# A two-layer decoder on one core: half steps of the layer-1 stream, and an explicit count of them ahead of each front piece

### Which function is being tuned?

```python
x = _layernorm(x + _L0_attn_ref(x, ...))
x = _layernorm(x + _L0_xattn_ref(x, ctx_768, ctx_768, ...))
x = _layernorm(x + _L0_ffn_ref(x, ...))
x = _layernorm(x + _L1_attn_ref(x, ...))
x = _layernorm(x + _L1_xattn_ref(x, ctx_768, mask_BxS2_bk0, ...))
x = _layernorm(x + _L1_ffn_ref(x, ...))
# _L1_xattn_ref, for each of the 12 heads:
scores = einsum('bqhd,bkhd->bhqk', q, k) / sqrt(64)
attn = softmax(where(mask, -inf, scores))
out = einsum('bhqk,bkhd->bqhd', attn, v)        # then @ Wo.T + bo
```

### What was edited?

Every step of the stream yields twice, after its first half and at its end, on all four engines. On TensorE the first half is the maxima's matmuls and the scores (with the turn of the head before), the second the transposes and the values; on ScalarE and GpSimd all but small parts are in the first half; on VectorE the reductions of the maxima of whole parts are in the first, the rest in the second. The counts of pieces of sublayers 4 and 6 double. `weave` and its weights go; in their place stands a table with one number for each front piece: how many stream pieces come ahead of it. There are four tables: for batch 0, for batch 1, for the loop, and for the end. What the stream still has after the last front piece follows behind it.

```diff
-def weave(front, stream, weights, n_stream):
-    total, done, b = sum(weights), 0, 0
-    for w in weights:
-        while (2 * b + 1) * total <= (2 * done + w) * n_stream and b < n_stream:
-            next(stream)
-            b += 1
-        next(front)
-        done += w
-    while b < n_stream:
-        next(stream)
-        b += 1
...
-            def fronts(b, stream, n, *parts):
-                weave(chain(*(part(k, b.plus(-2) if k == 5 else b) for k in parts)), stream, weights(*parts), n)
+            def fronts(b, stream, ahead, *parts):
+                for k in parts:
+                    front = part(k, b.plus(-2) if k == 5 else b)
+                    for n in ahead[k]:
+                        for _ in range(n):
+                            next(stream)
+                        next(front)
+                for _ in stream:
+                    pass
...
-            fronts(b0, part(8, b0), PIECES[8], 0, 1, 2, 3)
+            fronts(b0, part(8, b0), AHEAD[0], 0, 1, 2, 3)
...
-            fronts(b1, chain(part(7, b0), part(4, b0)), PIECES[7] + PIECES[4], 0, 1, 2, 3)
+            fronts(b1, chain(part(7, b0), part(4, b0)), AHEAD[1], 0, 1, 2, 3)
...
-                    stream = chain(part(6, b.plus(-2)), part(4, b.plus(-1)))
-                    fronts(b, stream, PIECES[6], 0)
-                    fronts(b, stream, IN_X0, 1)
-                    fronts(b, stream, PIECES[4] - IN_X0, 5, 2, 3)
+                    fronts(b, chain(part(6, b.plus(-2)), part(4, b.plus(-1))), AHEAD[2], 0, 1, 5, 2, 3)
...
-            stream = chain(part(6, last.plus(-1)), part(4, last))
-            for _ in range(PIECES[6] + IN_X0):
-                next(stream)
-            fronts(last.plus(1), stream, PIECES[4] - IN_X0, 5)
+            fronts(last.plus(1), chain(part(6, last.plus(-1)), part(4, last)), AHEAD[3], 5)
...
-        PIECES = [..., CUT * NPAIR, 2 + FFN + NORM,
-                  (XH - CUT) * NPAIR, 10, LOADING + 2 * XH + 4, 2 + NORM]
+        PIECES = [..., 2 * CUT * NPAIR, 2 + FFN + NORM,
+                  2 * (XH - CUT) * NPAIR, 10, LOADING + 2 * XH + 4, 2 + NORM]
+        AHEAD = [
+            {0: [0, 0, 0, 0, 0, 1, 0, 0, 0, 0, 0, 0, 0, 0, 0, 0, 0, 1, 0, 1, 0, 0, 0, 1, 0, 0, 2, 1, 0, 0, 0, 0, 0],
...
+            {0: [0, 1, 0, 0, 2, 0, 0, 0, 0, 0, 0, 1, 0, 0, 0, 1, 0, 1, 0, 1, 3, 1, 0, 0, 4, 2, 0, 0, 0, 3, 1, 1, 0],
...
+            {0: [0, 2, 0, 1, 3, 1, 0, 1, 1, 2, 1, 2, 1, 0, 0, 3, 0, 0, 2, 2, 4, 1, 2, 1, 5, 1, 2, 1, 0, 0, 0, 2, 0],
+             1: [2, 0, 4, 3, 0, 1, 0, 1, 5, 3, 2, 0, 0, 0, 0, 1, 1, 0, 0, 1, 1, 0, 0],
+             5: [1, 4, 1, 2, 2, 2, 0, 0, 0, 1],
+             2: [2, 1, 0, 3, 3, 0, 2, 3, 3, 0, 0, 1, 5, 2, 0, 2, 0, 2, 2, 2, 3, 0, 2, 1, 1, 0, 4, 1, 2, 1, 0, 0, 2, 0, 2],
+             3: [4, 2, 2, 0, 0, 0, 0, 1, 1, 0, 0, 1, 1, 0, 0, 3, 0, 1, 1, 1, 1, 2, 2, 1, 5, 2, 2, 2, 0, 0, 1, 0, 1]},
+            {5: [80, 1, 3, 4, 13, 7, 44, 8, 0, 8]},
+        ]
...
 # TensorE, cross_steps
                             turn(b.plus(-1), XH - 1, n)
+                        yield
                         if joins and p == 4:
...
 # ScalarE, cross_steps
                         exps(b, 1, h, p)
+                        yield
                         if not b.known(0) and 5 <= NPAIR * h + p < 5 + NORM:
...
 # GpSimd, cross_steps
                     sub(xp_l[0:k_, n % 3, 0:w], ...).then_inc(xa_l[1].sem, 1)
+                    yield
                     if not b.known(0) and 5 <= n < 5 + NORM:
...
 # VectorE, cross_steps
                                 reduce_part(bn, hn, q)
+                        yield
                         bn, hn = b.next_head(h + 1)
```

More of the change, by code:

```diff
@@ L93, in next_head @@
         return (None, None) if self.known(NB - 1) else (self.plus(1), h - XH)
-def weave(front, stream, weights, n_stream):
-    total, done, b = sum(weights), 0, 0
-    for w in weights:
-        while (2 * b + 1) * total <= (2 * done + w) * n_stream and b < n_stream:
-            next(stream)
-            b += 1
-        next(front)
-        done += w
-    while b < n_stream:
-        next(stream)
-        b += 1
-def spans(n, *runs):
-    out = [w for count, w in runs[:-1] for _ in range(count)]
-    return out + [runs[-1][1]] * (n - len(out))
 def chain(*parts):
@@ L517, in part @@
                 return counted(sublayer(n, b), PIECES[n])
-            def weights(*parts):
-                return [w for n in parts for w in spans(PIECES[n], *WEIGHT[n])]
-            def fronts(b, stream, n, *parts):
-                weave(chain(*(part(k, b.plus(-2) if k == 5 else b) for k in parts)), stream, weights(*parts), n)
+            def fronts(b, stream, ahead, *parts):
[7 more added lines that the diff above has]
+                    pass
             def alone(*parts):
@@ L552, in decoder_kernel @@
         NORM = 6
-        SELF = [[(1, 40), (1, 10), (2, 44), (1, 25), (2, 25), (3, 20), (3, 34), (1, 18), (2, 16), (1, 8), (1, 20), (3, 51), (3, 30), (1, 50), (2, 45), (1, 65), (4, 40), (0, 36)], [(1, 40), (1, 34), (2, 40), (1, 25), (2, 25), (3, 20), (3, 20), (1, 20), (2, 13), (1, 60), (1, 20), (3, 30), (3, 30), (1, 56), (2, 50), (1, 50), (4, 40), (0, 40)]]
-        WEIGHT = [SELF[0], [(1, 60), (1, 60), (4, 30), (1, 30), (1, 30), (7, 12), (1, 18), (1, 30), (0, 30)], [(1, 54), (1, 54), (5, 54), (1, 50), (4, 47), (8, 40), (8, 40), (1, 45), (0, 47)], SELF[1], None, [(1, 24), (1, 33), (2, 30), (0, 30)]]
         CUT = 9
-        IN_X0 = 13
         QUOTIENTS = 2
@@ L563, in decoder_kernel @@
         ROUTING = 5
-        PIECES = [SA + QUOTIENTS + NORM, 17 + NORM, EC + 4 + ROUTING + EC // 4 + NORM, SA + QUOTIENTS + NORM, CUT * NPAIR, 2 + FFN + NORM,
-                  (XH - CUT) * NPAIR, 10, LOADING + 2 * XH + 4, 2 + NORM]
+        PIECES = [SA + QUOTIENTS + NORM, 17 + NORM, EC + 4 + ROUTING + EC // 4 + NORM, SA + QUOTIENTS + NORM, 2 * CUT * NPAIR, 2 + FFN + NORM,
+                  2 * (XH - CUT) * NPAIR, 10, LOADING + 2 * XH + 4, 2 + NORM]
+        AHEAD = [
[14 rows of a table added]
+        ]
         TOTAL = XH * NPAIR
```

### Where does the old version spend its time?

How to read it: one execution, slowest core, us unless ns; L and a number is a source line. 1 busy time by engine, 2 the same in 40 slices (tenths; PEclk the granted TensorE clock), 3 DMA queues, 4 the chain that set the end, 5 groups by cost and what they waited for, 6 DMA issues and landing times.

```text
span 2068.3 us, 50292 instructions
## 1 busy us (share of the span) xinstructions
PE 1809.4 (87%) x19768; PEld 1388.0 (67%) x19768; DVE 1192.5 (58%) x3121; ACT 904.1 (44%) x1883; POOL 1012.5 (49%) x1088
## 2 busy tenths in 40 slices
PE   5677879899899989889898998989989888989997
PEld 2443567667676677666776676866767667767885
DVE  5354466654775557744675546755567545664553
ACT  2522344444444444445444454444544444444443
POOL 2402454556435563356635474455633566346664
PEclk6575699988999998998999998999989999899998
DMA  6100000001000010000100010000100000000000
GB/s 181 27 1 1 4 25 1 2 2 28 4 2 2 4 28 2 2 3 4 28 1 2 2 28 4 2 3 2 28 4 1 2 2 4 2 1 2 2 4 3
DMA packets 24141, 23.26 MB, mean 11 GB/s; under 512 B 16266, under 2 KB 22132, under 8 KB 23412
## 3 DMA queue, kind: packets, MB, share of 16 engines
q1 hardware_dynamic: 23892, 19.89, 3.5%
HBM read 18.83 MB, written 1.05 MB: 10 GB/s over the span
## 4 chain that ended last, share of the span: by engine, by line
PE 50%; POOL 16%; issue 16%; DVE 13%; ACT 4%; POOLq 0%; SPq 0%; DVEq 0%; DMA 0%; ACTq 0%
POOL xp_l L1458 9%; POOL pr_l L1458 5%; PE ps L945 4%; PE ps L947 4%; PE ps L946 4%; PE ps L912 3%; PE ps L1123 3%; PE ps L963 3%; PE ps L964 3%; PE ps L965 3%; DVE xmax_x L1817 2%; DVE smax L1739 2%; PE ps L985 1%; PE ps L1108 1%; PE ps L1110 1%
## 5 line engine op out<-in xcount | busy, mean ns | idle before, releaser
L1458 POOL TENSOR_TENSOR xp_l<-xp 128x512 f16<-128x512 f32 (+1 forms) x672 | 665.4, 991 | 827.3 <-ACT xp L1306 825.4
L1306 ACT ACTIVATE xp<-ps 128x512 f32<-128x512 f32 (+1 forms) x672 | 381.1, 567 | 574.4 <-PE ps L947 490.1
L1817 DVE TENSOR_REDUCE xmax_x<-ps 128x1 f32<-128x512 f32 x576 | 392.2, 687 | 298.4 <-PE ps L912 289.1
L1458 POOL TENSOR_TENSOR pr_l<-pr 128x512 f16<-128x512 f32 (+1 forms) x248 | 250.0, 1032 | 114.8 <-ACT pr L1258 111.5
L963 PE MATMUL ps<-c_tok,xp 128*128 128x97 f16 (+1 forms) x1248 | 201.0, 214 | 5.9 <-ACT oq L1316 5.4
L963 PE MATMUL ps<-cx_tok,xp 128*128 128x97 f16 (+1 forms) x1248 | 197.2, 211 | 6.7 <-ACT oq L1316 6.1
L965 PE MATMUL ps<-c_tok,xp_l 128*128 128x97 f16 (+1 forms) x1248 | 200.4, 213 | 0.0
L964 PE MATMUL ps<-c_tok,xp 128*128 128x97 f16 (+1 forms) x1248 | 200.3, 213 | 0.0
L964 PE MATMUL ps<-cx_tok,xp 128*128 128x97 f16 (+1 forms) x1248 | 196.5, 211 | 0.0
L965 PE MATMUL ps<-cx_tok,xp_l 128*128 128x97 f16 (+1 forms) x1248 | 196.4, 210 | 0.0
L945 PE MATMUL ps<-xq_h,c_hl 99*128 99x256 f16 (+1 forms) x624 | 180.3, 289 | 0.0
(11 more groups left out here) (365 smaller groups left out, 4453.5 us busy)
## 6 DMA issues: line engine op xcount, KB each, us to landing
ct<-in_ctxT SPq DMA_DIRECT2D x8, 600.4 KB
raw_tok<-in_ctx SPq DMA_DIRECT2D x8, 576.0 KB
c_wg<-in_wg SPq DMA_DIRECT2D x1, 1088.0 KB, 7.6
c_wu<-in_wu SPq DMA_DIRECT2D x1, 1088.0 KB, 9.7
c_wd<-in_wd SPq DMA_DIRECT2D x1, 1088.0 KB, 4.9
xin<-in_x SPq DMA_DIRECT2D x8, 128.0 KB, 2.1
out<-ys SPq DMA_DIRECT2D x8, 128.0 KB, 1.8
c_wd<-in_sel SPq DMA_DIRECT2D x1, 768.0 KB
```

Of the source, the lines that this page charges most:

```text
L1306: fn(xp_slot(i, n)[0:k_, 0:w], bank(first_bank + n % 2, k_, 0, w), ACT.Exp, scale=scale).then_inc(xa_e[i].sem, 1)
L1458: sub = lambda out, a, b_: nc.gpsimd.tensor_tensor(out, a, b_, ALU.subtract)
L1817: red(cross.xmax[:, t, c:c + 1], bank(PART_BANK[q], P, 0, PARTS[c][1]), AX.X, ALU.max).then_inc(xa_xd[1].sem, 1)
```

### How fast was the old version?

| | before |
|---|---|
| time, median of 3 (lowest to highest) | 2072.41 us (2070.93 to 2074.59) |
| span of the profiled execution (its own time is not listed apart) | 2068.3 us |
| TensorE (PE) matmul busy | 1809.4 us, 87% |
| VectorE (DVE) busy | 1192.5 us, 58% |
| GpSimd (POOL) busy | 1012.5 us, 49% |
| ScalarE (ACT) busy | 904.1 us, 44% |
| mean granted clock of TensorE | 0.904 |

### What was expected?

The prediction took TensorE's order to bound the time: 26 us of idleness filled and 6 us from a clock that falls less often, 2072 - 32 = 2040 us, range 1998 to 2076 us.

### What happened to the run time?

The kernel now needs 4.0% less time.

The changed kernel takes 1992.99 us (median of 4 runs, 1982.54 to 1999.41) against 2073.5 us before (four runs too, 2070.93 to 2075.58); the ratio is 0.9598, 95% interval 0.9565 to 0.9632.

The account below looks back on a forecast made before the run.

Parts of the forecast that it names:

- What bounds the kernel: TensorE's order on two interleaved chains bounds the time; busy 1185.74 of 1320 us from 480 to 1800 us, 134 us idle.
- a sixth of 157 us of idleness: TensorE from 260 to 1800 us: about 157 us of idleness, a sixth taken as filled by stream work, 26 us.
- a clock that falls less often: TensorE's granted clock, 0.93 of 2.4 GHz from 480 to 1800 us: falling less often saves an estimated 6 us.
- The idleness ahead of the loop: TensorE's idleness before the loop, within the 157 us counted from 260 to 1800 us, a sixth of which is filled.
- the three waits of the front: TensorE's front waits: 16.6 us on self attention's maxima, 13.9 us on their transposes, 11.8 us on routing weights; none over 2.9 us.
- The way to a slower time: Bunched half steps lengthen the stream's chain; TensorE waits 2.5 us more in seven batches, 2090 us; slower by over 0.2%: 0.19.

### Why was the prediction right in direction and less than half in size?

The main cause: in the loop, TensorE works in a fixed order on two independent chains, and the new tables put pieces of one chain where the other waits for another engine. That took 46.7 us off TensorE's idleness, and the lower clock that went with it gave about 26 us more. The halved steps without the placement bring nothing, and the placement, rounded to whole steps, brings a quarter or less. Against 2070.7 to 2073.5 us before, the halved steps under the old proportional weaving took 2096.9 us, the new tables rounded to whole steps 2051.2 us (up) and 2056.5 us (down), both together 1993.0 us. The halved steps and the tables with the loop's numbers one front piece too early took 2099.4 us. TensorE's wait for the maxima of self attention shows the same: 18.4 us in the loop before and 6.2 us with both changes, but 10.6 to 15.6 us in each of these four variants.

The order that the tables set holds for all four engines at once, and no run moved one engine alone. So it is not shown how much of the gain comes from TensorE's own order and how much from that of ScalarE, VectorE and GpSimd, which end its waits.

The loop in the profiled executions, from one cut of the work to the same cut (us; the median time is that of the whole kernel):

| kernel | median time | loop | TensorE idle | busy at 1.2 GHz | work |
|---|---|---|---|---|---|
| before | 2073.5 | 1410.5 | 139.5 | 186.4 | 1177.8 |
| both changes | 1993.0 | 1330.2 | 92.8 | 134.7 | 1170.0 |
| half steps, old weaving | 2096.9 | 1425.9 | 143.5 | 213.2 | 1175.8 |
| tables, whole steps (up) | 2051.2 | 1388.4 | 127.6 | 181.0 | 1170.3 |
| tables, whole steps (down) | 2056.5 | 1383.6 | 124.5 | 147.5 | 1185.3 |
| loop table one piece early | 2099.4 | 1439.4 | 166.2 | 182.1 | 1182.2 |
| before, with filler matmuls | 2073.0 | 1402.7 | 119.1 | 141.0 | 1213.1 |

"Work" is the busy time with that at 1.2 GHz counted half, so loop = idle + work + half of the busy time at 1.2 GHz. Without the filler it stays within 1170 to 1185 us, a spread that no run explains; most of what the kernels differ in is idleness and clock.

Point by point, as the prediction had it:

- What bounds the kernel was right: TensorE's order and its idleness. The gain came from there, 46.7 us directly and 25.9 us by the clock.
- The forecast filled a sixth of 157 us of idleness, 26 us. This is the first step that failed, in its size: a third of the 139.5 us of the loop went, 46.7 us. The sixth was a guess. It took the waits to be the front's; but of the waits in the loop's list 47 us were in the stream's own matmuls, and 15 us of the gain came there (30 us came from the front's). The wait of the values for ScalarE's copy, for one, fell from 11.5 to 0.7 us. It needs the placement (12.0 us with half steps under the old weaving) but not always the half step: it is 9.6 us with the tables rounded up and 0.7 us with them rounded down.
- The forecast added 6 us for a clock that falls less often, with no working behind it. This is the second step that failed, again in its size: TensorE's busy time at 1.2 GHz in the loop fell by 51.7 us, worth about half of that, 25.9 us, over four times as much. The trace of before suggested the link: in it, TensorE waits 2.0 us for the routing weights at 786.6 us, and at 789.8 us the granted clock falls to 0.50 for 13.7 us. Useless matmuls added ahead of four waits bear it out: that busy time fell from 186.4 to 141.0 us with no useful work moved. The link is not one to one: with the loop's table one piece early, idleness rose to 166.2 us and the busy time at 1.2 GHz stayed at 182.1 us; in the start of the changed kernel idleness fell by 12.5 us and that busy time rose from 132.4 to 161.8 us. Each is the reading of one execution; in four runs of the changed kernel the mean granted clock went from 0.902 to 0.927 and the time from 1999 to 1983 us, but of thirteen runs of the kernel before the one with the highest clock, 0.913, was the slowest, 2078.5 us.
- The Trainium skill, page "TensorE: Matmul & The Clock Gate", section "HAM oscillation — how this bites in real kernels", counts the cost of a throttled stretch as its length times 1 - 1.2/2.4. By that rule 51.7 us cost 25.9 us, an estimate. The traces agree: the matmuls of the values follow one another every 81 ns at 1.2 GHz and every 43 ns at 2.4 GHz in the trace of before (medians), and the work counted so differs by 0.7% between the two kernels (1177.8 and 1170.0 us).
- The sum of the parts is 46.7 + 25.9 + 7.7 (less work, unexplained) = 80.3 us, all of it in the loop. The idleness ahead of the loop, for which the prediction also took a share, brought nothing: the time up to the loop is 420.6 and 420.3 us, that behind it 237.2 and 238.3 us.
- Of the three waits of the front that the prediction named, that on self attention's maxima fell from 18.4 to 6.2 us, that on their transposes hardly (13.9 to 12.9 us), and that on the routing weights went (11.8 to 0.9 us), with half of it back at the next wait of the same chain (4.9 to 10.1 us).
- The way to a slower time, bunched half steps that stretch the stream's own chain so that TensorE waits longer for it, does not show in the sum: the wait of the stream's maxima for VectorE grew from 13.4 to 19.4 us, but that of the projections for the same reductions went (9.5 us), 22.9 to 19.4 us together.

What was not settled: whether tables made for whole steps would come near 1993 us, which engine's order the gain needs, and how much the table of each sublayer brings.

### What carries over to other kernels?

Where one engine takes two independent chains in a fixed order, look at each of its waits in the steady stretch and put a piece of the other chain between the instruction that starts the round trip and the one that waits; in this kernel proportional spreading left 139.5 us of idleness in the loop, and explicit counts with halved steps 92.8 us. Cut the pieces where the waits are: here a finer cut without placement cost 26 us, placement rounded to the coarse cut kept 15 to 20 of 80 us, and a table off by one piece was 29 us slower than proportional spreading of whole steps. Look at the lower clock beside TensorE's idleness: in this loop it gave half as much again as the idleness did (25.9 and 46.7 us), though in the start of the same kernel less idleness came with more time at 1.2 GHz.

### What did the runs show of the hardware that was not expected?

In the loop of the kernel before, TensorE was at 1.2 GHz for 201 of 1410 us, in stretches of 3.4 to 13.7 us, though none of its waits there was longer than 2.9 us. Most of these stretches came behind such waits. One of the longest did not: at 458.7 us the clock fell for 13.7 us, after 7.7 us in which TensorE was idle for 0.1 us (in the line: length; busy time and count of TensorE, its weight loads, VectorE, ScalarE and GpSimd; granted clock, DMA share, GB/s). Why it fell there is open.

```profile
451.00:458.70 7.70, 7.60 (x141) 5.71 (x138) 1.83 (x6) 5.08 (x11) 7.70 (x9) 1.00 0.01 3
```

The fall at 789.8 us shows in the starts of the values' matmuls, 0.04 us apart before it and 0.08 us after it:

```profile
789.63 0.21 PE L963 MATMUL ps<-c_tok,xp 128*128 128x97 f16 x1
789.67 0.21 PE L964 MATMUL ps<-c_tok,xp 128*128 128x97 f16 x1
...
789.84 0.28 PE L964 MATMUL ps<-c_tok,xp 128*128 128x97 f16 x1
789.92 0.28 PE L965 MATMUL ps<-c_tok,xp_l 128*128 128x97 f16 x1
```

Filling four waits of each batch with useless matmuls raised the granted clock of the loop from 0.93 to 0.95 and changed the time by a ratio of 1.0005 (0.9989 to 1.002). In the loop of the profiled execution they cost 35 us of work and brought 20 us of covered idleness and 23 us by the clock; outside it they cost 9 us.
